# Other PSUM banks and earlier bias loads at the end of an attention stage, and the output products in two runs on TensorE

**Trace summary.** How to read it: one execution, slowest core, us unless ns; L and a number is a source line. 1 busy time by engine, 2 the same in 40 slices (tenths; PEclk the granted TensorE clock), 3 DMA queues, 4 the chain that set the end, 5 groups by cost and what they waited for, 6 DMA issues and landing times. The chain is left out here.

```text
span 1163.7 us, 25357 instructions
## 1 busy us (share of the span) xinstructions
PE 1047.4 (90%) x8340; PEld 780.9 (67%) x8340; DVE 763.3 (66%) x1796; ACT 733.7 (63%) x1500; POOL 567.1 (49%) x675
## 2 busy tenths in 40 slices
PE   4888779899999999999999629999999999999996
PEld 3677534445454445555554419999999999999996
DVE  4777466668777887777774526666666666656663
ACT  3776506556666656666667218777777777777773
POOL 2677512335555555555555543456555454435442
PEclk9999959999999999999999559999999999999999
DMA  5689957788878887888867115999999999999992
GB/s 173 185 260 223 287 137 100 102 110 113 130 110 127 116 123 117 125 116 120 116 142 268 60 42 174 338 334 337 334 335 332 332 332 329 335 319 336 330 336 57
DMA packets 212639, 241.30 MB, mean 207 GB/s; under 512 B 53006, under 2 KB 187613, under 8 KB 212547
## 3 DMA queue, kind: packets, MB, share of 16 engines
q1 hardware_dynamic: 195810, 222.05, 74.5%
q0 software_dynamic: 15552, 17.30, 7.9%
q10 hardware_dynamic: 1188, 0.85, 0.2%
HBM read 197.70 MB, written 41.68 MB: 206 GB/s over the span
## 5 line engine op out<-in xcount | busy, mean ns | idle before, releaser
L1032 ACT ACTIVATE pt<-ps 128x512 f32<-128x512 f32 (+1 forms) x352 | 194.3, 566 | 178.6 <-PE ps L896 177.2
L1307 POOL DMA_INDIRECT out_rows<-yg,tab x64 | 145.4, 2271 | 221.6 <-DMA out_rows<-yg,tab 194.8
L1341 PE MATMUL ps<-xgT,w_sb 128*128 128x128 f32 x2048 | 240.9, 276 | 0.0
L1341 PEld LDWEIGHTS ps<-xgT,w_sb 128*128 128x128 f32 x2048 | 235.3, 193 | 0.2
L1098 DVE CUSTOM_DVE_ANT_0 masked_scores<-ps,tri 128x384 bf16<-128x384 f32 (+1 forms) x256 | 153.5, 620 | 58.3 <-PE ps L851 57.7
L1425 DVE TENSOR_TENSOR w_lo<-w_sb,w_hi 128x2048 fp32r<-128x2048 f32 x64 | 146.7, 2292 | 60.0 <-ACT w_hi L1390 60.0
L1390 ACT CAST w_hi<-w_sb 128x2048 fp32r<-128x2048 f32 x64 | 121.5, 1898 | 88.1 <-PE ps L1358 87.9
L851 PE MATMUL ps<-qk 96*128 96x384 bf16 (+3 forms) x512 | 144.4, 315 | 22.7 <-DVE negm L1098 10.1
L768 POOL TENSOR_SCALAR_AFFINE_SELECT pt<-pt 128x512 f32<-128x512 f32 x128 | 82.9, 648 | 154.0 <-ACT pt L1032 153.9
L1395 ACT ACTIVATE hT<-ps,b1T 128x128 f32<-128x128 f32 x512 | 146.4, 369 | 11.7 <-PE ps L1341 6.6
L1356 PE MATMUL ps<-w_hi,h_hi 128*128 128x256 f32 x512 | 151.3, 296 | 0.0
(11 more groups left out here) (157 smaller groups left out, 1789.6 us busy)
## 6 DMA issues: line engine op xcount, KB each, us to landing
w_sb<-in_L_ffn_w SPq DMA_DIRECT2D x128, 1024.0 KB, 7.7
qk_parts<-parts SPq DMA_DIRECT2D x96, 192.0 KB, 4.3
qk<-qk_parts SPq DMA_DIRECT2D x32, 576.0 KB, 6.3
qk<-qk_parts SPq DMA_DIRECT2D x96, 128.0 KB, 6.9
qk<-qk_parts SPq DMA_DIRECT2D x96, 64.0 KB, 7.2
x_sb<-in_x SPq DMA_DIRECT2D x8, 512.0 KB, 5.2
v_rows<-va SPq DMA_DIRECT2D x8, 512.0 KB, 4.6
vs<-v_rows SPq DMA_DIRECT2D x32, 128.0 KB, 8.0
```

The costliest lines, as they stand in the source:

```text
L1032: act.activation(dst, src, ACT.Exp).then_inc(b_exp, 1)
L1307: pool.indirect_dma_start(out=out, out_offset=bass.IndirectOffsetOnAxis(ap=tab[:, a.s - 1, 0:1].bitcast(U32), axis=0), in_=yg[:, a.u], in_ ...
L1341: mm = pe.matmul(ps[:, 2 + 2 * (a.u % 2) + n // 4, (n % 4) * P:(n % 4 + 1) * P], w1_sb[:, a.u, c, n * P:(n + 1) * P], xgT[:, a.u % 2, c, : ...
```

**Starting point.**

- time, median of 3 runs: 1172.28 us (1166.16 to 1172.53)
- profiled execution: its own time: 1165.46 us
- profiled execution: span: 1163.7 us
- PE busy: 1047.4 us (90%)
- DVE busy: 763.3 us (66%)
- ACT busy: 733.7 us (63%)
- POOL busy: 567.1 us (49%)
- 430 to 535 us (whole steps of `attend`): PE, DVE busy of 105 us: 99.94, 84.07
- 640 to 703 us (end of `attend`, start of `experts`): PE, POOL busy of 63 us; granted clock: 28.98, 30.69; 0.54
- 740 to 1163 us (`experts`): PE busy of 423 us: 412.49

**Computes.**

```python
B, T, C, H, D, TC = 8, 512, 256, 16, 16, 64      # and E = 64 experts, K = 3, 128 slots each, hidden 1024
xn = layernorm(x)
y  = softmax(causal(q @ k.T) / 4) @ v + softmax(qc @ kc.T / 4) @ vc        # by head
x  = x + y @ Wp + bp
xf = layernorm(x).reshape(-1, 256)
top_l, top_i = top_k(xf @ gate_w + gate_b, 3)
gates = softmax(top_l)
pos = place of each (token, choice) in its expert's queue, by a running count; kept where pos < 128
h = gelu(buf @ w1 + b1);  out = x + sum over choices of gate * (h @ w2 + b2)
```

**Patch.** In the steps without attention work, the logits, places and normal-by-channel products use banks that attention has left, the deviation is computed one step earlier on POOL (between the second and third scatter), and the biases are loaded and transposed within `attend`. In all steps `negate` goes from POOL to DVE, `largest` from slot 9 to slot 10, two drains are added on DVE, and the output products of blocks 2, 3 and cross are issued together in slot 1, those of blocks 0 and 1 in slot 10.

```diff
+        def logits_bank(r):
+            return R_BANK if r.s + LAG + 1 <= TOTAL + 1 else A_BANK
+        def places_bank(r):
+            return R_BANK if r.s + LAG + 2 <= TOTAL + 1 else A_BANK + 1
+        def normal_bank(r):
+            return T_BANK if r.s + LAG + 1 <= TOTAL + 3 else B_BANK
...
 # sync
+                if a.s == TOTAL + 1:
+                    sp.dma_start(b1_rows[:], b1.rearrange(...)).then_inc(b1_in, 16)
+                if a.s == TOTAL + 3:
+                    sp.wait_ge(b_psum, NB * TOTAL)
+                    sp.dma_start(b2p, bias_d[:, 0:E].rearrange("i e c -> i (e c)")).then_inc(b2_in, 16)
...
 # gpsimd step
-                if r[2].exists:
-                    negate(r[2])
                 if m.exists:
                     split_maxima(m)
-                if r[1].exists:
+                if r[1].exists and a.back(3).exists:
                     deviation(r[1])
                 if b.exists:
                     mask(b, 0)
                 if r[2].exists:
-                    scatter(r[2])
+                    scatter(r[2], 0)
+                    scatter(r[2], 1)
+                if r[0].exists and not b.exists:
+                    deviation(r[0])
+                if r[2].exists:
+                    scatter(r[2], 2)
...
 # tensor step
-                    if k == 0 and o.exists:
+                    if k == 1 and o.exists:
                         outputs(o, 2)
-                    if k == 1 and o.exists:
                         outputs(o, 3)
+                        cross_outputs(o)
+                    if k == 1 and a.s == TOTAL + 3:
+                        biases_by_unit()
                     if k == 1 and r[0].exists:
                         y_by_channel(r[0], m)
                     if k == 1 and r[2].exists:
                         places(r[2])
-                    if k == 2 and o.exists:
-                        cross_outputs(o)
...
-                    if k == 9 and b.exists:
+                    if k == 10 and b.exists:
                         outputs(b, 0)
-                    if k == 11 and b.exists:
                         outputs(b, 1)
...
 # vector step
-                    if k == 9 and r[1].exists:
+                    if k == 10 and a.exists and r[1].exists:
                         largest(r[1])
-                between()
                 if r[0].exists:
+                    between()
                     dve.bn_aggr(mv[:, r[0].u % 2], stats[:])
-                if r[1].exists:
-                    largest_index(r[1])
-                if r[0].exists or r[1].exists:
                     dve.drain()
-                if r[0].exists:
                     variance(r[0])
                 if r[1].exists:
+                    if not a.exists:
+                        largest(r[1])
+                    dve.drain()
+                    negate(r[1])
+                    largest_index(r[1])
+                    dve.drain()
                     compare(r[1])
...
 # experts: no loads of b1 and b2 on sync; tensor:
-            pe.wait_ge(setup, 32)
+            tokens_by_channel(At(0, 0, E))
+            pe.wait_ge(b2_in, 16)
             pe.wait_ge(ones_ready, 1)
-            for g in range(E * FC // P):
-                mm = pe.transpose(ps[:, 7, g * P:(g + 1) * P], b1_rows[:, g, :], ident[:])
-            mm.then_inc(b1_psum, 1)
-            tokens_by_channel(At(0, 0, E))
-            pe.wait_ge(b1_ready, 1)
```

More of the change, by code:

```diff
@@ L116, in layer_kernel @@
         w_in = [whole.enter_context(nc.semaphore(f"w_in{r}")) for r in range(U)]
+        b1_in, b2_in = (whole.enter_context(nc.semaphore(n)) for n in ("b1_in", "b2_in"))
+        qk = whole.enter_context(nc.sbuf_tensor("qk", [P, U, 3, G, S], BF16))
+        b1_rows = whole.enter_context(nc.sbuf_tensor("b1_rows", [P, E * FC // P, P], F32))
+        b1T = whole.enter_context(nc.sbuf_tensor("b1T", [P, E * FC], F32))
+        b2p = qk[0:PARTS].rearrange("p u w g n -> p (u w g n)")[:, 0:E * C]
         with ExitStack() as first:
@@ L119, in sb @@
                 return first.enter_context(nc.sbuf_tensor(name, shape, dt))
-            qk = sb("qk", [P, U, 3, G, S], BF16)
             cks = sb("cks", [P, 2, H, SC], BF16)
@@ L171, in layer_kernel @@
             attend(nc, ps, ident, identb, qk, cks, vs, cvs, maskb, tri, loads, qk_in, v_in, c_in, route_in, parts_out, v_out,
-                   w1, w2, w1_sb, w2_sb, w_in, x, wp_sb, gw_sb, bp_sb, gb_sb, xn_d, tab_d, out)
-        experts(nc, ps, ident, w1, b1, w2, xn_d, tab_d, bias_d, out, w1_sb, w2_sb, w_in)
+                   w1, w2, w1_sb, w2_sb, w_in, b1, b1_rows, b1T, b1_in, bias_d, b2p, b2_in, x, wp_sb, gw_sb, bp_sb, gb_sb, xn_d, tab_d, out)
+        experts(nc, ps, ident, w1, w2, xn_d, tab_d, out, w1_sb, w2_sb, w_in, b1T, b2p, b2_in)
 def stores(par, end):
@@ L607, in attend @@
 def attend(nc, ps, ident, identb, qk, cks, vs, cvs, maskb, tri, loads, qk_in, v_in, c_in, route_in, parts_out, v_out,
-           w1, w2, w1_sb, w2_sb, w_in, x, wp_sb, gw_sb, bp_sb, gb_sb, xn_d, tab_d, out):
+           w1, w2, w1_sb, w2_sb, w_in, b1, b1_rows, b1T, b1_in, bias_d, b2p, b2_in, x, wp_sb, gw_sb, bp_sb, gb_sb, xn_d, tab_d, out):
     TOTAL = B * U
@@ L666, in attend @@
         row = sb("row", [P, B * NT, TOPK, 2], I32)
-        passed, consts = sem("passed"), sem("consts")
+        passed, consts, b1_psum = sem("passed"), sem("consts"), sem("b1_psum")
         m_in = [sem("m_in0"), sem("m_in1")]
@@ L735, in step @@
                     store(a.back(LAG + 2))
+                if a.s == TOTAL + 1:
+                    sp.dma_start(b1_rows[:], b1.rearrange("e (c p) -> (e c) p", p=P).rearrange("(g q) p -> q g p", q=P)).then_inc(b1_in, 16)
+                if a.s == TOTAL + 3:
+                    sp.wait_ge(b_psum, NB * TOTAL)
+                    sp.dma_start(b2p, bias_d[:, 0:E].rearrange("i e c -> i (e c)")).then_inc(b2_in, 16)
                 if 0 <= a.s - TOTAL < U:
@@ L784, in deviation, with scatter @@
                 pool.tensor_tensor(rstd[:, r.u % 2:r.u % 2 + 1], base[:, r.u % 2:r.u % 2 + 1], power[:], ALU.pow).then_inc(rstd_ready, 1)
[L786 to L797, removed]
+            def scatter(r, k):
+                if k == 0:
+                    wait_apart(pool, row_ready, r.s, passed)
+                pool.indirect_dma_start(out=tab_d, out_offset=bass.IndirectOffsetOnAxis(ap=slot[:, r.u, k:k + 1], axis=0),
+                                        in_=row[:, r.s - 1, k, :], in_offset=None, bounds_check=CAP * E - 1,
+                                        oob_is_err=False).then_inc(table_out[r.u], 16)
             def step(a):
@@ L952, in normal_by_channel @@
                 wait(pe, mT_ready, min(m.s, TOTAL))
-                wait(pe, yT_ready, min(r.s + 1, TOTAL))
+                if normal_bank(r) == T_BANK:
+                    wait(pe, yT_ready, min(r.s + 1, TOTAL))
+                else:
+                    pe.wait_ge(b_exp, NB * TOTAL)
                 wait(pe, xnT_ready, r.s - 1)
                 for c in range(KC):
-                    mm = pe.transpose(ps[:, T_BANK, c * P:(c + 1) * P], xn[:, r.u % 2, c * P:(c + 1) * P], ident[:])
+                    mm = pe.transpose(ps[:, normal_bank(r), c * P:(c + 1) * P], xn[:, r.u % 2, c * P:(c + 1) * P], ident[:])
                 mm.then_inc(xnT_psum, 1)
@@ L960, in gate_logits @@
                 pe.wait_ge(xnT_ready, r.s)
-                wait(pe, x1_ready, min(r.s + 1, TOTAL))
-                wait(pe, place_read, r.s - 1)
-                pe.matmul(ps[:, R_BANK, 0:E], one[:], gb_sb[:], start=True, stop=False)
+                if logits_bank(r) == R_BANK:
+                    wait(pe, x1_ready, min(r.s + 1, TOTAL))
+                    wait(pe, place_read, r.s - 1)
+                else:
+                    pe.wait_ge(a_max, NA * TOTAL)
+                    wait(pe, top_ready, r.s - 1)
+                pe.matmul(ps[:, logits_bank(r), 0:E], one[:], gb_sb[:], start=True, stop=False)
                 for c in range(KC):
-                    mm = pe.matmul(ps[:, R_BANK, 0:E], xnT[:, r.u % 2, c, :], gw_sb[:, c, :], start=False, stop=(c == KC - 1))
+                    mm = pe.matmul(ps[:, logits_bank(r), 0:E], xnT[:, r.u % 2, c, :], gw_sb[:, c, :], start=False, stop=(c == KC - 1))
                 mm.then_inc(lg_psum, 1)
@@ L971, in places @@
                 wait(pe, place_read, r.s - 1)
-                pe.matmul(ps[:, R_BANK, 0:E], before[:], chosen[:, r.u, :], start=True, stop=False)
-                pe.matmul(ps[:, R_BANK, 0:E], ones[:], sofar[:, r.u, :], start=False, stop=True).then_inc(place_psum, 1)
+                if places_bank(r) != R_BANK:
+                    pe.wait_ge(a_max, NA * TOTAL)
+                pe.matmul(ps[:, places_bank(r), 0:E], before[:], chosen[:, r.u, :], start=True, stop=False)
+                pe.matmul(ps[:, places_bank(r), 0:E], ones[:], sofar[:, r.u, :], start=False, stop=True).then_inc(place_psum, 1)
             def step(a):
@@ L1002, in step, with biases_by_unit @@
                         gate_logits(r[1])
```

(36 more changed lines are left out.)

**Forecast.** TensorE was taken to bound attention (nearly full) and the experts, a chain of small operations the steps after the last unit. Savings 2 + 10 + 2 = 14 of 1172 us gave 1158 us, between 1140 and 1177 8 times in 10.

**Effect.** Run time went up by 3.1%.

The changed kernel takes 1207.31 us (median of 4 runs, 1201.61 to 1233.77) against 1171.63 us for the kernel before in the same set of runs. The ratio is 1.0306 (95% interval 1.0258 to 1.0354): 3% slower.

What follows compares the result with a forecast made beforehand.

Steps and rivals of the forecast that it cites:

- Fewer runs save TensorE time.: Attention steps: five output-product runs become two, which could save TensorE 0.48 us a step, 15 us in 32 steps.
- Later maxima take nearly all of this back; 2 us are left.: Attention steps: VectorE gets slot 2's scores later and reaches slot 5's maxima later; of 15 us saved, 2 us count.
- The way to the other side: Attention steps: VectorE starves at slots 1 and 10, each grows 0.7 us, 22 in all against 12 won; 1182 us.
- The steps after attention become 10 us shorter in all.: End of attention: negate on VectorE, earlier deviation and separate banks open GpSimd's circle; 2 us for each of about five steps.
- The experts start 2 us earlier: Experts' start: the wait for bias loads and 1.12 us of transposes leave the path, some 2 us.
- Negate and the drains on VectorE: Attention steps: they give VectorE slightly more to do, part of why it reaches slot 5's maxima later; no separate size.

**Why the prediction was wrong.**

The forecast was 1158 us, 14 less than before; the kernel takes 36 us more. The main cause of the 3% loss is that the cross products left slot 2. In the kernel before they kept TensorE at work for 1.0 us while ScalarE finished an exponential and copied y by channel. Moved to slot 1, ahead of y and of slot 2's scores, for which that exponential waits, they leave a hole in slot 3, and in 13 of 23 full steps TensorE's clock falls to half behind the hole. Shown: with this one call moved in the kernel before, it takes 1207.31 us (ratio 1.033); with it put back in the changed kernel, 1174.95 (ratio 1.0067).

- *Fewer runs save TensorE time.* Right, and in size: three fixed parts of 0.16 us, 0.48 us a step, were forecast. Run by run the starts after give 0.71 us for blocks 2 and 3 (0.60 + 0.38 before), 0.97 for cross (1.00) and 1.67 for blocks 0 and 1 (1.02 + 0.81), 0.46 us saved. The Trainium skill, page "TensorEngine Tiling (Array Packing)", section "Key Properties", says that a change of tiling mode drains the engine; the fixed 0.16 us of each run between full-width products agrees with that, though no run here tells the drain apart from other fixed costs.
- *Later maxima take nearly all of this back; 2 us are left.* This step failed, and with it the sign of the forecast. The waits grew by 0.90 us a step at full clock: 0.77 for ScalarE's copy of y, which the forecast did not have at all, and 0.13 (0.34 to 0.47) for VectorE's maxima, which it did. 0.90 less 0.46 is the measured growth from 15.03 to 15.46 us, 10 us in 23 full steps.
- *The clock was left out.* In the profiled execution those 23 steps took 379.65 us, 24 us more than 23 times 15.46, all in steps whose granted clock is below 1.0. It fell from 2.4 to 1.2 GHz after two waits, of 0.77 and 0.47 us, close together. With seven redundant products put into those waits the clock stayed at 1.0, the full steps took about 15.5 us (two of them 16.0 and 16.3), 22 us less in all, and the kernel took 1189.49 us (ratio 1.0191), 17.8 less. So in the full steps the waiting is the smaller part of the loss (10 us) and the clock after it the larger (24 us). The Trainium skill, page "TensorE: Matmul & The Clock Gate", section "A second HAM failure mode: psum-queue depth-cycling", describes a kernel whose short idle times between groups of products make the clock swing between half and full. This trace agrees: behind the two waits the clock reads 1.00, then 0.50, then 1.00 again in one step.
- *The way to the other side*, VectorE starving in slots 1 and 10, each step 0.7 us longer and 1182 us in all, had the right place in part and was far too small: the 23 full steps grew by 1.45 us on average, the first wait is for ScalarE, and the long run in slot 10 does no harm (with it kept and the cross products in slot 2 the kernel takes 1174.95 us).
- *The steps after attention become 10 us shorter in all.* This step failed too: the stretch from the last transpose of the maxima to the load of the slot table went from 74.74 to 75.84 us. GpSimd's negate, and behind it the scatters, were taken for the circle that sets the 7.36 us of a step. On GpSimd's own rows of before each step's first scatter comes after an idle time of 2.76 us that ends with VectorE's slot numbers, so the scatters did not fill the step:

```profile
653.53 1.05 POOL L795 DMA_INDIRECT slot_table<-row,slot  x1 [2.76 <-DVE slot L1191]
```

  With negate moved the steps took 7.29 us. The circle goes through TensorE's order of work, and the projection still waits there for the pick, although the places have another bank. With all output runs in their old places and the projection freed of that wait, the steps took 6.71 us and the stretch 73.78 us instead of 75.69: even then 2 us, not 10.
- *The experts start 2 us earlier*: right, 1.54 us (9.11 to 7.57 from table load to first product).
- Negate and the drains on VectorE were called slight. With all output runs in their old places, the rest of the change alone takes 1174.02 us, a ratio of 1.0064, with steps of 15.39 us instead of 15.03: TensorE waits for the choice of experts. In the whole change this cost is hidden behind the larger wait: the kernel before with nothing but the output runs moved takes 1204.57 us (ratio 1.0308), as long as the whole change. Which of negate, the drains and the later `largest` costs how much was not tried.

**What to carry to other kernels.**

Before moving a long product, ask what the other engines do while it runs: its value may be the latency that it covers, and the engine's fixed cost saved by merging runs (0.46 us a step here) is small beside a wait opened elsewhere (0.77 us, and the clock that fell behind it). Look for every wait between the old and the new place, also on engines that look idle. And to call an engine the limit of a chain, read the idle time ahead of its instructions first.

**What was unexpected of the hardware.**

A wait of 0.77 us and one of 0.47 us, close together, were followed in 13 of 23 steps by a stretch at 1.2 GHz, in which eight transposes took 1.91 us instead of 1.04. Nine of the other ten steps had the same wait of 0.77 us and kept the clock at 1.00; what decides between the two no run shows. Seven needless products in the place of the waits made the kernel 17.8 us faster. With the cross products in slot 2, other waits (30 us in all over about the same steps, against 42) left the clock at 1.00.
